# A fused attention and expert kernel on one core: another table of places for its planner, zero transfers set free, and 24 more idle products

## The chip, the cores and the metric

The kernel runs on one core of one Trainium2 chip. The metric is device time in microseconds (us), as the median of several executions. The engines are named as in the profile: PE (TensorE, matrix products; PEld is its weight load), DVE (VectorE), ACT (ScalarE), POOL (GpSimd) and SP (SyncE, which here only issues DMAs; SPq and ACTq are the DMA queues that SP and ACT feed).

## What is computed

Eight batches of 512 rows of 128 numbers are normalised. One branch is attention with 16 heads of 8, rope, and a mask that lets a page of 32 rows see its own and earlier pages. The other is a mixture of eight experts, of which each row takes two. The product of both is added to the input.

```python
def reference(...):
    xn = _layernorm(x, axis=-1)
    s = _L0_attn_ref(xn, wq, w_down, wk_up, wv_up, wo)
    g = _silu(_L0_ffn_ref(xn, rw1, rb1, rw2, rb2, ew1, eb1, ew2, eb2))
    return x + s * g

def _L0_attn_ref(x, wq, w_down, wk_up, wv_up, wo):
    q = (x @ wq).reshape(B, T, H, D)
    lat = x @ w_down
    k, v = (lat @ wk_up).reshape(B, T, H, D), (lat @ wv_up).reshape(B, T, H, D)
    q, k = _apply_rope(q, cos, sin), _apply_rope(k, cos, sin)
    scores = jnp.einsum('bqhd,bkhd->bhqk', q, k) * scale
    scores = jnp.where(pages[None, :] <= pages[:, None], scores, min)
    return jnp.einsum('bhqk,bkhd->bqhd', softmax(scores), v).reshape(B, T, E) @ wo

def _L0_ffn_ref(x, ...):
    logits = jax.nn.silu(t @ rw1 + rb1) @ rw2 + rb2
    w = softmax(logits of the two largest, others -inf)
    eh = jax.nn.silu(jnp.einsum('td,edh->teh', t, ew1) + eb1[None])
    return t + jnp.einsum('te,ted->td', w, jnp.einsum('teh,ehd->ted', eh, ew2) + eb2[None])
```

## The kernel before

The work is cut into steps, each written kind(b, n): a kind, a batch or burst b and a number n. Attention runs over 8 batches b and, within one, over 4 groups g of 4 heads. For a batch: x_cols(b, 1) turns the normalised rows into columns, proj(b, 0) and proj(b, 1) make queries and keys (PE L655, rope on DVE L1004 and L1005), split(b, 0) and split(b, 1) cut them into a high and a low part (DVE L1010 to L1018), SP writes them out (spread, L552 and L554) and reads them back by head (stack(b, g), L566 and L570). For a group six steps max(b, 6g + m) compute scores once to take row maxima (PE L699, DVE L1024 row_max), negate and neg_max turn the maxima round (DVE L1031, PE L706, ACT L871) and SP puts them into the query rows (neg, L575). Then six steps scores(b, 6g + e) compute the transposed scores (PE L717, L720, L721), ACT takes exponentials (L880), and pv(b, g) multiplies with the values (PE L735). out_rows, out_cols and project finish the batch.

The expert branch has a router for each batch (router, logits), and then once, for all rows: top (11 steps on DVE, L1069 to L1079), count (L1086 to L1095), ranks (PE L682 to L684, DVE L1102 to L1115) and places (DVE L1119 to L1128). Places says where in slot_rows each row goes. POOL then scatters the normalised rows there with 64 indirect DMAs (scatter, L1214), three to a chunk; a chunk also waits for a number of exponentials that paces it (L1212), which `AT["scatter"]` sets. slot_rows has been zeroed before that by five transfers from ACT's queue (zero, L841). SP loads the experts' tiles (load(burst, tile), L587 the weights, L589 the rows), four tiles to a burst; the first load waits for all 64 scatters. For each of ten bursts PE does slots_in (L771), layer1 (L780) and layer2 (L790), with ACT's silu between them, and SP stores the result (L595). POOL gathers the results back with 64 indirect DMAs (gather, L1227), also paced by exponentials: the first one waits for scores(6, 1). DVE combines them (combine, L1154), ACT takes the silu (gate, L918), and DVE makes the result (L1168, L1169), which SP stores (L617).

The order of the steps on every engine is no part of the code that runs: `agenda()` lists all steps with a place (a number on a scale of groups, from the table `AT`), a cost and what they must come after, and `program()` walks through that list and gives every engine, again and again, the step that could start first among the next `LOOK` ones. It also gives each PE step its banks of the accumulator `ring` (8 banks). Every engine then takes its steps strictly in that order, and waits on semaphores for what a step needs. So one number of the table can move steps on all engines. The products in question are in max_scores: ahead of the very first maximum PE multiplies ones with ones (idle_products), into a bank that is overwritten.

## Time and profile before

| | us |
|---|---|
| median of 3 runs | 465.45 (465.31 to 466.11) |
| the profiled execution | 466.11 |
| its span, first to last instruction | 464.0 |
| PE busy | 426.3 (92%) |
| DVE busy | 347.9 (75%) |
| ACT busy | 303.2 (65%) |
| POOL busy | 147.8 (32%) |

The span is that of one execution taken by the profiler. Busy time of PE is from modelled ends of pipelined matmuls. A line number names a line of the kernel; a row that groups several instructions ends in their count (x4). A bracket at the end of a row says how long the engine stood idle before it and what ended that.

### The profile page before, as it was taken

How to read it: one execution, taken by the hardware profiler on the slowest of the kernel's cores; microseconds unless marked ns; L12 is line 12 of the kernel's file. 1: busy time of each engine (PE TensorE's matmuls, PEld its weight loads, DVE VectorE, ACT ScalarE, POOL GpSimd, SP SyncE). 2: the span in 40 equal slices, each digit the busy share in tenths (PEclk: the TensorE clock that was granted, in tenths of full speed). 3: DMA queues.
4: the chain of work that ended last, by engine and by line, in shares of the span. 5: the costliest groups of instructions: out<-in, count | busy, mean ns of one | idle time of the engine just before them, and what ended most of it. 6: DMA issues, size and time to landing. Idle time of an engine off the chain costs nothing.

```text
span 464.0 us, 8155 instructions
## 1 busy us (share of the span) xinstructions
PE 426.3 (92%) x2991; PEld 309.7 (67%) x2991; DVE 347.9 (75%) x658; ACT 303.2 (65%) x464; POOL 147.8 (32%) x171
## 2 busy tenths in 40 slices
PE   8489987999999998999999999999999998999773
PEld 6276754585567565778789787779786675565442
DVE  5999997899897898555935655754475977988784
ACT  7813575646557663777777787767896655646782
POOL 4087000077777770000000000000000177777760
PEclk9779999999999999999999999999999998999959
DMA  6842795324643336768775666775724395343361
GB/s 189 218 137 66 222 411 180 106 86 151 207 140 122 106 107 184 224 169 238 200 212 160 182 167 179 227 213 155 216 55 136 110 300 169 89 123 90 109 184 47
DMA packets 70896, 76.41 MB, mean 165 GB/s; under 512 B 10760, under 2 KB 48776, under 8 KB 70344
## 3 DMA queue, kind: packets, MB, share of 16 engines
q1 hardware_dynamic: 59840, 59.75, 44.5%
q0 software_dynamic: 4096, 8.40, 6.3%
q10 hardware_dynamic: 6920, 7.74, 5.1%
q8 instruction: 24, 0.39, 0.4%
q14 instruction: 16, 0.13, 0.1%
HBM read 44.40 MB, written 33.56 MB: 168 GB/s over the span
## 4 chain that ended last, share of the span: by engine, by line
PE 58%; DVE 11%; POOL 10%; DMA 6%; issue 5%; ACT 5%; SPq 2%; ACTq 0%; POOLq 0%; DVEq 0%
PE ring L735 10%; PE ring L699 10%; PE ring L717 7%; PE ring L790 7%; PE ring L780 6%; DVE row_max L1024 6%; POOL slot_rows L1214 6%; POOL pair_in L1227 5%; ACT probs L880 3%; PE ring L631 2%; PE ring L720 2%; ACT k_head L848 2%; DMA pair_in<-y_rows,place 2%; DMA q_stack<-rows 2%; PE ring L721 2%
## 5 line engine op out<-in xcount | busy, mean ns | idle before, releaser
L1024 DVE TENSOR_REDUCE row_max<-ring 128x4 f32<-128x512 f32 (+2 forms) x192 | 192.2, 1040 | 54.0 <-PE ring L699 52.9
L880 ACT ACTIVATE probs<-ring 128x768 f32<-128x768 f32 (+1 forms) x192 | 161.2, 882 | 58.8 <-PE ring L717 44.2
L1227 POOL DMA_INDIRECT pair_in<-y_rows,place x64 | 61.8, 966 | 215.8 <-ACT probs L880 197.9
L699 PE MATMUL ring<-k_head,q_stack 108*128 108x512 f32 (+1 forms) x352 | 113.3, 412 | 6.3 <-DVE row_max L1024 3.1
L1214 POOL DMA_INDIRECT slot_rows<-xn,place x64 | 62.3, 973 | 67.9 <-DVE place L1124 48.7
L717 PE MATMUL ring<-q_stack,k_head 128*128 128x512 f32 (+1 forms) x256 | 76.3, 400 | 7.8 <-DMA q_stack<-rows 4.8
L735 PE MATMUL ring<-probs,v_cols 128*32 128x512 f32 (+3 forms) x1024 | 77.7, 445 | 3.0 <-ACT probs L880 2.9
L699 PEld LDWEIGHTS ring<-k_head,q_stack 108*128 108x128 f32 x352 | 59.3, 192 | 24.0 <-DVE row_max L1024 8.3
L735 PEld LDWEIGHTS ring<-probs,v_cols 128*32 128x32 f32 x1024 | 30.5, 111 | 50.2 <-issue 38.3
L717 PEld LDWEIGHTS ring<-q_stack,k_head 128*128 128x128 f32 x256 | 44.0, 193 | 25.3 <-DMA q_stack<-rows 7.1
L887 ACT COPY o_cols<-ring 128x512 f32<-128x512 f32 x32 | 18.7, 586 | 50.0 <-PE ring L735 49.7
L720 PE MATMUL ring<-q_stack,k_head 128*128 128x256 f32 x128 | 37.8, 317 | 0.6 <-DVE row_max L1024 0.3
L780 PE MATMUL ring<-slots_t,area 128*128 128x256 f32 x156 | 36.6, 385 | 1.0 <-DVE row_max L1024 0.9
L790 PEld LDWEIGHTS ring<-area,work 128*128 128x128 f32 x312 | 36.3, 192 | 0.6 <-issue 0.2
L790 PE MATMUL ring<-area,work 128*128 128x128 f32 x312 | 36.6, 275 | 0.0
L912 ACT ACTIVATE work<-ring,area 128x256 f32<-128x256 f32 x78 | 30.6, 474 | 9.1 <-PE ring L780 9.0
L1142 DVE TENSOR_TENSOR work<-ring,area 128x256 f32<-128x256 f32 x39 | 14.7, 419 | 28.3 <-PE ring L790 28.2
L721 PE MATMUL ring<-q_stack,k_head 128*128 128x256 f32 x128 | 33.7, 286 | 0.0
L780 PEld LDWEIGHTS ring<-slots_t,area 128*128 128x128 f32 x156 | 28.8, 190 | 7.2 <-DVE row_max L1024 1.8
L807 ACT ACT_TABLE_LOAD x25 | 32.1, 1283 | 0.4
L720 PEld LDWEIGHTS ring<-q_stack,k_head 128*128 128x128 f32 x128 | 24.7, 193 | 7.7 <-ACT probs L880 2.5
L721 PEld LDWEIGHTS ring<-q_stack,k_head 128*128 128x128 f32 x128 | 24.8, 194 | 0.8 <-issue 0.2
(140 smaller groups left out, 444.7 us busy)
## 6 DMA issues: line engine op xcount, KB each, us to landing
area<-w_pack SPq DMA_DIRECT2D x39, 321.0 KB, 2.9
q_stack<-q_rows SPq DMA_DIRECT2D x32, 192.0 KB, 2.9
k_head<-k_rows SPq DMA_DIRECT2D x128, 48.0 KB
area<-slot_rows SPq DMA_DIRECT2D x39, 128.0 KB, 3.1
y_rows<-work SPq DMA_DIRECT2D x39, 128.0 KB, 2.6
q_rows<-roped_hi SPq DMA_DIRECT2D x16, 256.0 KB, 3.0
k_rows<-roped_hi SPq DMA_DIRECT2D x16, 256.0 KB, 3.2
slot_rows<-pair_in ACTq DMA_DIRECT2D x4, 1024.0 KB, 8.7
```

The lines of the kernel that those rows point to most:

```text
L699: last = mm(ps[:, k, 0:each * width].rearrange("p (c w) -> p c w", c=each), q_stack[0:MAX0, g, i * P:(i + 1) * P], k_head[0:MAX0, r:r + ea ...
L717: last = mm(ps[:, r, j * P:T], k_head[:, h, j * P:(j + 1) * P], q_stack[:, g, j * P:T], start=True, stop=True)
L720: mm(ps[:, r, 0:2 * P], k_head[:, h, 3 * P:T], q_stack[:, g, 2 * P:T], start=True, stop=True)
L721: last = mm(ps[:, r, 2 * P:T], k_head[:, h, 2 * P:3 * P], q_stack[:, g, 2 * P:T], start=True, stop=True)
L735: last = mm(ps[32 * r:32 * r + 32, 0, dst:T], v_cols[:, tile, GH * g + r, :], probs[:, g % 2, r, src:src + T - dst], start=(tile == 0), st ...
L780: last = mm(ps[:, c % 2, f * ROWS:(f + 1) * ROWS], w_ring[:, BURST * (burst % 2) + c, f * P:(f + 1) * P], slots_t[:, c * ROWS:(c + 1) * RO ...
L790: last = mm(ps[:, 0, (c % 2) * ROWS + a * E:(c % 2) * ROWS + (a + 1) * E], hidden[:, c, f, a * P:(a + 1) * P], w_ring[:, BURST * (burst % ...
L807: activation(table_out[:, loads[0]:loads[0] + 1], table_in[:], func)
L880: activation(probs[:, g % 2, 2 * half:2 * half + 2, OFFSET[j] + lo:OFFSET[j] + T], ps[:, :, lo:T], ACT.Exp, scale=SCALE).then_inc(exp_done, 1)
L1024: reduce(row_max[:, g, i, heads[0]:heads[-1] + 1].rearrange("p (a c) -> p a c", c=each), ps[:, :, 0:each * (i + 1) * P].rearrange("p a (c ...
L1214: G.indirect_dma_start(slot_rows, bass.IndirectOffsetOnAxis(ap=place[:, which, t:t + 1], axis=0), xn[:, t, :], None).then_inc(scattered, 16)
L1227: G.indirect_dma_start(pair_in[:, b % 2, which, t * E:(t + 1) * E], None, y_rows, bass.IndirectOffsetOnAxis(ap=place[:, which, at:at + 1], ...
```

## The change

Three things differ. The table of places has other numbers and the planner looks at 20 steps instead of 28. The five zero transfers need not follow an exponential any more. And idle_products issues 32 products instead of 8.

```diff
-AT = dict(proj=(-1.705, -1.775, -0.507, 1.423, 1.822, -1.165), router=(-0.253, 0.217), max=-1.399, max_step=0.106, neg=-1.08,
-          pv=1.167, stats=-9.37, route=2.82, scatter=5 / 3, burst=(13.864, 0.98), load=-3.182, gather=24)
-LOOK, DRIFT = 28, 0.02
+AT = dict(proj=(-1.842, -1.366, -0.718, 1.634, 2.068, -1.321), router=(-0.035, 0.157), max=-1.409, max_step=0.122, neg=-1.15,
+          pv=0.674, stats=-9.37, route=2.181, scatter=8 / 3, burst=(11.72, 1.005), load=4.58, gather=24)
+LOOK, DRIFT = 20, 0.02
...
     for k in range(NZERO):
-        add(0.1 + 0.2 * k, "act", ("zero", k, 0), 0.7, (("act", ("scores", 0, 2 * k)), 0))
+        add(0.1 + 0.2 * k, "act", ("zero", k, 0), 0.7)
...
                 if b == m == 0:
-                    idle_products(ps[:, 0, 0:P], 8)
+                    idle_products(ps[:, 0, 0:P], 32)
```

On DVE, batch 0, where the ranks are made ready. Before, the ranks (L1102) stand behind a split of batch 2, five maxima, the weights and a negation:

```order
L1010 TENSOR_TENSOR rope_t<-rope_t,turn 128x512
L1011 TENSOR_TENSOR rope_t<-rope_t 128x512
L1016 CAST roped_hi<-rope_t 128x512
L1018 TENSOR_TENSOR roped_lo<-rope_t,roped_hi 128x512
L1024 TENSOR_REDUCE row_max<-ring 128x4
L1024 TENSOR_REDUCE row_max<-ring 128x2 x3
L1133 TENSOR_SCALAR pair_w<-top 128x32
L1134 TENSOR_SCALAR pair_w<-top 128x32
L1024 TENSOR_REDUCE row_max<-ring 128x2
L1031 TENSOR_SCALAR neg_max<-row_max 128x16
L1032 SCALAR_TENSOR_TENSOR neg_max<-row_max,neg_max 128x16
L1102 COPY work<-ring 128x256
```

Now they come right behind the count (L1095) and three maxima:

```order
L1095 TENSOR_SCALAR before<-lane,lane_of 128x128
L1024 TENSOR_REDUCE row_max<-ring 128x4 x2
L1024 TENSOR_REDUCE row_max<-ring 128x2
L1102 COPY work<-ring 128x256
L1103 COPY per_e<-ring 128x8
```

The split, both rope steps of batch 2, gap and weights, and max(1, 1) to max(1, 5) now follow the places, while the other maxima of batch 0, max(1, 0) and a negation stand between ranks and places.

On PE, the first step of the first burst of experts (L771, slots_in(0, 0)). Before it stands in the third group of batch 3, behind scores(3, 11):

```order
L706 MATMUL ring<-ident,neg_max 32x128
L720 MATMUL ring<-q_stack,k_head 128x256
L721 MATMUL ring<-q_stack,k_head 128x256
L720 MATMUL ring<-q_stack,k_head 128x256
L721 MATMUL ring<-q_stack,k_head 128x256
L699 MATMUL ring<-k_head,q_stack 128x384 x2
L771 MATMUL ring<-ident,area 128x128 x8
L699 MATMUL ring<-k_head,q_stack 128x384 x2
L699 MATMUL ring<-k_head,q_stack 128x512 x4
L780 MATMUL ring<-slots_t,area 128x256 x8
```

Now it stands right behind scores(2, 23), the last of batch 2:

```order
L699 MATMUL ring<-k_head,q_stack 128x512 x2
L720 MATMUL ring<-q_stack,k_head 128x256
L721 MATMUL ring<-q_stack,k_head 128x256
L720 MATMUL ring<-q_stack,k_head 128x256
L721 MATMUL ring<-q_stack,k_head 128x256
L771 MATMUL ring<-ident,area 128x128 x8
L699 MATMUL ring<-k_head,q_stack 128x384 x4
L699 MATMUL ring<-k_head,q_stack 128x512 x2
L780 MATMUL ring<-slots_t,area 128x256 x8
```

All ten bursts move up by about one batch of attention, and pv(2, 2) stands ahead of the first one. Further down pv(5, 3), values(6, 0) and max(6, 10) come ahead of scores(6, 1), for which the gather waits.

On SP, the first loads of expert tiles (L587, L589). Before, attention's transfers stand between them:

```order
L587 DMA area<-w_pack 128x642
L589 DMA area<-slot_rows 128x2x128
L575 DMA q_stack<-rows 8x4x128
L586 TENSOR_LOAD tile_e
L586 ISA x2
L587 ISA
L587 DMA area<-w_pack 128x642
L589 DMA area<-slot_rows 128x2x128
L566 DMA q_stack<-q_rows 96x512
L570 DMA k_head<-k_rows 24x512 x4
L552 DMA k_rows<-roped_hi 16x8x512 x2
L554 DMA k_rows<-roped_lo 16x8x512
```

Now the eight loads of bursts 0 and 1 stand in one row behind neg(2, 3), and stack(3, 2) and neg(3, 0) follow them:

```order
L570 DMA k_head<-k_rows 24x512 x4
L575 DMA q_stack<-rows 8x4x128
L586 TENSOR_LOAD tile_e
L586 ISA x2
L587 ISA
L587 DMA area<-w_pack 128x642
L589 DMA area<-slot_rows 128x2x128
L586 TENSOR_LOAD tile_e
L586 ISA x2
L587 ISA
L587 DMA area<-w_pack 128x642
L589 DMA area<-slot_rows 128x2x128
```

On ACT zero(0) to zero(3) now follow router(0, 0) and zero(4) follows x_cols(1, 0); before, the five stood between the exponentials of batch 0.

## Rows read from the trace of the kernel before

**Rows 1.** Busy us by stretch: PE, PEld, DVE, ACT, POOL, clock, DMA share, GB/s.

```profile
29.00:366.30 337.30, 326.23 (x2319) 241.14 (x2318) 248.85 (x420) 226.00 (x356) 76.33 (x94) 1.00 0.57 169
...
168.90:366.30 197.40, 192.73 (x1414) 151.98 (x1406) 123.01 (x200) 144.02 (x236) 3.48 (x4) 1.00 0.62 177
...
200.00:340.00 140.00, 139.67 (x1036) 113.57 (x1037) 79.90 (x132) 107.14 (x178) 0.00 (x0) 1.00 0.67 189
...
29.80:91.80 62.00, 56.93 (x358) 37.95 (x361) 56.28 (x116) 34.96 (x53) 13.23 (x31) 1.00 0.59 193
```

**Rows 2.** The chain that ended last, in order: start us, us, what.

```profile
172.34 4.30 DMA slot_rows<-xn,place
...
449.94 2.83 DMA pair_in<-y_rows,place
452.79 1.15 DVE xn L1154 x4
```

**Rows 3.** Timeline of the start: start us, us, engine, line, operation, tiles, count.

```profile
25.61 3.76 PE L631 MATMUL ring<-ones 128*128 128x128 f32 x16
29.02 2.54 PE L699 MATMUL ring<-k_head,q_stack 108*128 108x512 f32 x9
...
29.83 5.82 DVE L1024 TENSOR_REDUCE row_max<-ring 128x4 f32<-128x512 f32 x6 [0.25 <-PE ring L699]
```

**Rows 4.** Stretches as in rows 1, for the clock (third number from the end).

```profile
17.00:29.00 12.00, 8.91 (x34) 7.58 (x35) 11.52 (x56) 6.80 (x12) 4.36 (x3) 0.50 0.65 199
...
388.00:391.50 3.50, 3.50 (x10) 2.83 (x11) 2.81 (x3) 1.40 (x2) 2.66 (x3) 0.56 0.73 207
```

**Rows 5.** Timeline of DVE up to the places.

```profile
75.21 0.69 DVE L1024 TENSOR_REDUCE row_max<-ring 128x4 f32<-128x512 f32 x1 [2.06 <-PE ring L699]
...
76.11 0.68 DVE L1010 TENSOR_TENSOR rope_t<-rope_t,turn 128x512 f32<-128x512 f32 x1
...
78.69 4.08 DVE L1024 TENSOR_REDUCE row_max<-ring 128x4 f32<-128x1024 f32 x4
82.69 0.17 DVE L1133 TENSOR_SCALAR pair_w<-top 128x32 f32<-128x32 f32 x1
...
83.68 1.23 DVE L1024 TENSOR_REDUCE row_max<-ring 128x2 f32<-128x1024 f32 x1 [0.74 <-PE ring L699]
...
88.05 0.73 DVE L1004 STREAM_SHUFFLE rope_t<-ring 128x512 f32<-128x512 f32 x1
...
89.27 0.41 DVE L1119 TENSOR_TENSOR work<-work,per_e 128x256 f32<-128x256 f32 x1
...
91.29 0.20 DVE L1124 CAST place<-place_f 128x64 int32<-128x64 f32 x1
```

**Rows 6.** Timeline of POOL, the first and the last of 64 scatters.

```profile
91.80 1.24 POOL L1214 DMA_INDIRECT slot_rows<-xn,place  x1 [48.69 <-DVE place L1124]
...
172.34 0.96 POOL L1214 DMA_INDIRECT slot_rows<-xn,place  x1 [0.30 <-issue]
```

**Rows 7.** Timeline of SP's queue, the first expert loads.

```profile
177.72 0.39 SPq L587 DMA_DIRECT2D area<-w_pack  x1
178.16 0.43 SPq L589 DMA_DIRECT2D area<-slot_rows  x1
179.36 0.37 SPq L587 DMA_DIRECT2D area<-w_pack  x1
```

**Rows 8.** DMA issues on the page: tiles, queue, count, KB each, us to landing.

```profile
area<-slot_rows SPq DMA_DIRECT2D x39, 128.0 KB, 3.1
...
slot_rows<-pair_in ACTq DMA_DIRECT2D x4, 1024.0 KB, 8.7
```

**Rows 9.** Timeline of PE: pv(2, 2), and scores(6, 0) with scores(6, 1).

```profile
166.74 2.36 PE L735 MATMUL ring<-probs,v_cols 128*32 128x512 f32 x32
...
365.39 1.08 PE L717 MATMUL ring<-q_stack,k_head 128*128 128x512 f32 x4
```

**Rows 10.** Timeline of POOL, the first of 64 gathers.

```profile
368.78 1.00 POOL L1227 DMA_INDIRECT pair_in<-y_rows,place  x1 [195.49 <-ACT probs L880]
```

## The prediction

> **What bounds the kernel now.** I read the busy shares by stretch first [rows 1]. From 29.0 to 366.3 us TensorE (PE) is busy 326.2 of 337.3 us, and from 200 to 340 us, where attention and the expert products run together, 139.7 of 140. VectorE (DVE) is full only at the start: 56.3 of 62.0 us between 29.8 and 91.8. So PE is the bound almost everywhere, with 11.1 us of waits to win before 366 us. The chain of waits [rows 2] shows a second thing that the shares hide: it runs through GpSimd (POOL) twice, 0.96 us at a time. The scatter of the rows ends at 172.3 us, with 4.3 us for its last DMA; the gather ends at 449.9 us, 2.8 us later the last combine starts at 452.8, and the output follows to 464.0. Whatever starts those two trains late moves all that hangs on their ends.
>
> **The 24 added products.** Sixteen matmul records (8 fp32 products, two records each) start at 25.61 us and the first max scores follow at 29.02: 0.213 us a record [rows 3]. That is at half clock (1.2 GHz); the stretch 17 to 29 us shows 0.50, and from 29 us on 1.00 [rows 4, 1]. Now 64 records stand there. PE is as busy before them as it was, so I let the clock rise at about 30.0 us again: 4.4 us at 0.213 carry 20.6 records, the other 43.4 take half of 0.213, 4.6 us, and max scores start at 34.65, 5.6 us later. At half clock throughout it would be 39.3, at full clock from the first record 32.4; I take the middle, since the full clock of the row begins where I put it. Do they hide behind something? DVE's constants and the first copy end just before 29.8 and DVE then starts on the first maximum at 29.83 without a pause [rows 3]; the diff gives it nothing else to do before it. Its first maximum moves to about 35.1 (0.45 after the matmul at full clock instead of 0.8), and so does all behind it.
> The notes argue for such products: the Trainium skill, TensorE: Matmul & The Clock Gate (What's actually happening), says that PE's default is the throttled clock and that activity releases it. By that rule the larger batch protects the clock; in this trace eight products were followed by full clock up to 366 us at least, so the rule has nothing to add to the sum.
>
> **Zeros, earlier.** ScalarE (ACT) issues four of the five zero transfers right after the first router activation instead of between the exponentials of batch 0. Four of 1 MB with 8.7 us to landing [rows 8] now run beside the first stack loads; those are needed only at 34.65, so the added products cover them. Without that cover I would price them at one landing, up to 8.7 us, on the first maximum. What they free is the stretch around 60 us: DVE waits 2.06 us at 75.2 for a stack load [rows 5]. I take that wait as gone. The Trainium skill, DMA: Bandwidth & Descriptors (Issuing engines are not separate DMA queues), says that transfers started by different engines end up on the same 16 engines and interleave, which speaks against moving them onto the first stack loads; the first stack was there by 29.0; 8.7 us on top is 37.7, so the sum by that rule would be 3 us more than mine.
>
> **Ranks and places, earlier.** The scatter cannot start before the places are converted (91.29 us, then POOL at 91.80) [rows 5, 6]. DVE spends 62.0 us from its first maximum to there. The new order puts behind the places what stood before them: a rope split (76.11 to 78.69, 2.6), five maxima (78.69 to 82.7 and 1.2 at 83.68: 5.3), two rope pairs at 1.2 (88.05 to 89.27), and 0.7 of small ones (a negation, gap and weights, under 0.2 each): 11.0 in all. The waits of 2.06 and 0.74 go with them [rows 5]. The other 2.9 us of waits and links I keep, as PE must still feed seven maxima and the ranks. So 62.0 - 11.0 - 2.8 = 48.2, and the scatter starts at 35.1 + 48.2 = **83.3** (82 if PE feeds DVE without a gap, 85 if the exponential that paces chunk 0, now the ninth pair instead of the sixth, is late). That is 8.5 us earlier than before, though it would be 14 without the products.
>
> **The scatter's train.** Its 64 DMAs take 172.34 - 91.80 = 80.5 us from first to last [rows 6]. No pacing shows in that row (0.96 busy, 0.30 between), and attention goes faster than the chunks, so it stays 80.5. SyncE (SP) issued the first expert load at 177.72, 5.4 after the last scatter [rows 7]. The next load follows 1.64 later; four make 4.9, the last slot transfer is issued 0.44 into its load and lands in 3.1 [rows 7, 8]: 8.5. From the scatter's start to the first burst's inputs it is 80.5 + 5.4 + 8.5 = 94.4 us. Before, SP broke the four loads up with attention's transfers and the burst stood 27 us further down in PE's order; now the loads stand in a row, and slots_in(0) comes directly after the last scores of batch 2.
> So the inputs are there at 83.3 + 94.4 = **177.7**.
>
> **When PE gets there.** Before, PE was done with those scores and the pv(2,2) behind them, which now stands ahead, at 169.0 [rows 9]. Taking the rows from 29.0 to 366.3 and from 168.9 to 366.3 apart [rows 1], PE worked 133.5 and waited 6.4 us from 29.0 to 168.9. It restarts at 34.65, so it gets there at 168.2 if nothing waits and 174.5 if all waits stay; with the 2.1 at 75 us and some others gone, about 171. PE takes its queue in order, and behind slots_in stand maxima that it could do. It stops there for **6.7 us**. SP is held by the same wait; behind its load stand stack(3,2) and the negated maxima of batch 3, which PE asks for only after the burst, so this costs nothing more if 8 loads of 1.64 (13 us) are out by 183 and PE's burst ends near 187.
>
> **From there to the gather.** The work from 168.9 to 366.3 was 192.7 us of 197.4 [rows 1]. The gather's first DMA goes out at 368.78, after the exponential whose scores end at 366.4 (I cut at 366.3) [rows 9, 10]. The new order puts pv(5,3), values(6) and one maximum ahead of those scores, 3.6 us (2.3 as in the 32-record row, 0.9, 0.4). So 177.7 + 192.7 + 3.6 = 374.0 with no wait left. An idle PE loses its clock: from 388.0 us, where it had waited for DVE, it ran 3.5 us at 0.56 [rows 4]. I add half of 3.5, 1.7 us: **375.7**, 9.4 later than before.
>
> **The end.** From those scores to the end it was 97.7 us, and the gather sets it: 64 DMAs from 368.78 to 449.94, 2.8 to land, the last combine, and behind it on DVE the last output rows [rows 2, 10]. None of that is changed. PE is 3.6 us further on by then, but DVE's order holds combine(0) and waits for the gather. So 464.0 + 9.4 = 473.4. The profiled execution took 466.11 for a span of 464.0, and the median is 0.66 below that one: 473.4 + 2.1 - 0.66 = **474.9 us**.
>
> **Rivals.**
> 1. PE never waits (the other side). If the expert inputs are there when PE comes, at 171 or before, PE runs from 34.65 through all its work: 34.65 + 326.2 + 3.6 = 364.5 for the scores that start the gather, 1.8 earlier than before, 463.6 us. It decides at a scatter start of 76.6 us or earlier (171 less 94.4). For it speaks that the order was planned as if the loads were there; against it the 80.5 us of POOL and the products, which push DVE. With half of the 11.1 us of waits kept it is 469.1 already.
> 2. The batch is cheaper than I say or DVE's list shorter: full clock from the first record (2.2 us less), a scatter at 82 (1.3 less) and no clock loss (1.7): 469.7.
> 3. The stop costs more than its length. In the stretch 17 to 29 us the half clock lasted 12 us and more after a wait at the start [rows 4]; 12 us at half are 6 lost instead of 1.7: 479.2. The same price comes from SP: the negated maxima of batch 3 land after PE's burst, some 2 us a burst for the first two or three.
>
> **How the numbers follow.** My case with its small errors (471 to 478) gets 0.67; rival 2 and what lies between (468 to 471) 0.12; rival 3 (478 to 481) 0.11; the no-wait case 0.10, split by how many waits it keeps: 0.04 faster, 0.04 within 0.2%, 0.02 slower. 0.2% is about what a measurement of this kernel can tell from no change. Range 468.5 to 480.5.
>
> **What would show it.** Right: the first max scores near 34.7 and DVE's first maximum near 35.1; first scatter DMA near 83, last near 164; first expert load near 169; PE idle some 7 us ahead of the first L771, which starts near 178, with a half-clock stretch after it; first gather DMA near 378, and the span 95 us longer than that. Wrong: no wait of PE ahead of L771, or a scatter start under 77 us; a gather that starts before 370; an end that is not tied to the gather.

## The result, and the profile after

| | before | after |
|---|---|---|
| median, measured side by side | 465.38 (462.84 to 466.11, 4 runs) | 487.99 (481.49 to 489.99, 4 runs) |
| ratio after to before, 95% interval | | 1.044 (1.036 to 1.053) |
| the profiled execution and its span | 466.11, 464.0 | 486.89, 484.7 |
| PE busy | 426.3 (92%) | 436.8 (90%) |
| DVE, ACT, POOL busy | 347.9, 303.2, 147.8 | 347.8, 302.3, 146.6 |

The kernel after ran 21 times in all, from 481.5 to 494.2 with a median of 489.9, and the ratio is taken over its five fast runs (within 1.5% of the fastest), the others counting as slow. By the medians of the table the kernel became slower by 22.6 us. The forecast was slower by 9.5, with a range that ended at 480.5. DVE, ACT and POOL do the same work. PE's extra 10.5 us are 5.5 of products (9.21 against 3.76) and, for the most part, matmuls that ran at half clock.

The stretches of the kernel after, with the columns of [rows 1]; the clock is the third number from the end:

```profile
36.87:174.47 137.60, 133.23 (x911) 88.93 (x911) 123.63 (x218) 81.16 (x120) 68.02 (x77) 1.00 0.44 134
180.72:386.72 206.00, 201.04 (x1449) 157.52 (x1450) 126.53 (x203) 144.24 (x236) 0.00 (x0) 0.98 0.55 160
174.47:180.72 6.25, 0.00 (x1) 0.04 (x1) 0.67 (x1) 0.81 (x1) 0.00 (x0) 0.65 0.90 269
17.00:30.00 13.00, 9.79 (x40) 8.46 (x41) 11.91 (x55) 6.92 (x12) 5.56 (x3) 0.52 0.97 359
...
176.60:186.80 10.20, 6.08 (x20) 5.54 (x21) 3.47 (x4) 2.50 (x3) 0.00 (x0) 0.51 0.96 285
244.80:248.20 3.40, 3.40 (x18) 3.40 (x18) 0.63 (x2) 1.30 (x2) 0.00 (x0) 0.53 0.00 0
200.00:340.00 140.00, 135.77 (x969) 108.96 (x971) 78.23 (x126) 103.36 (x171) 0.00 (x0) 0.99 0.63 182
```

Up to the first burst of experts PE does what it did before: 133.2 us of work in 137.6 (133.5 before, the difference of two rows of [rows 1]). Then it stands still for 6.25 us. From 200 to 340 us, where it was idle for 0.3 of 140 us before, it is now idle for 4.2. And it has two new stretches at half clock. Most of its idle time between the first burst and the gather, 4.2 of 5.0 us, is for negated maxima, small transfers that SP issues (us in total, times, longest):

```profile
PE ring L717 <- DMA q_stack<-rows: 4.2, 4, 2.3
```

The start, PE's and DVE's timeline (to be read beside [rows 3]) and SP's queue:

```profile
25.73 9.21 PE L631 MATMUL ring<-ones 128*128 128x128 f32 x64
36.87 1.87 PE L699 MATMUL ring<-k_head,q_stack 108*128 108x512 f32 x8 [1.93 <-issue]
```

```profile
37.37 3.55 DVE L1024 TENSOR_REDUCE row_max<-ring 128x4 f32<-128x512 f32 x4 [8.00 <-PE ring L699]
```

```profile
26.00 0.34 SPq L566 DMA_DIRECT2D q_stack<-q_rows  x1
26.38 6.38 SPq L570 DMA_DIRECT2D k_head<-k_rows  x4
```

The products end at 34.9, as priced, but the first max scores stand 1.9 us longer: the four transfers of keys that they need took SP 6.38 us to issue (1.61 before), and began 2.3 us later, at a DMA share of 0.97. The releaser reads "issue" because PE's wait is one for several transfers; what ended it is read from SP's queue.

The places on DVE, then the scatter and the first loads on POOL and SP (beside [rows 5], [rows 6] and [rows 7]), and PE's stop:

```profile
85.05 0.20 DVE L1124 CAST place<-place_f 128x64 int32<-128x64 f32 x1
```

```profile
86.24 1.24 POOL L1214 DMA_INDIRECT slot_rows<-xn,place  x1 [43.84 <-ACT probs L880]
...
168.25 0.96 POOL L1214 DMA_INDIRECT slot_rows<-xn,place  x1 [0.31 <-issue]
```

```profile
171.56 0.39 SPq L587 DMA_DIRECT2D area<-w_pack  x1
172.00 0.42 SPq L589 DMA_DIRECT2D area<-slot_rows  x1
...
176.76 0.44 SPq L589 DMA_DIRECT2D area<-slot_rows  x1
```

```profile
174.19 0.28 PE L721 MATMUL ring<-q_stack,k_head 128*128 128x256 f32 x1
180.72 1.94 PE L771 MATMUL ring<-ident,area 128*128 128x128 f32 x8 [6.25 <-DMA area<-slot_rows]
```

The scatter's first DMA follows the end of the places by 0.99 us, where it was 0.31 before, and its releaser is now an exponential: the eighteenth, which the new pacing asks for, ended at 85.31.

Below is the wait in the middle, on PE and on SP. SP issues eight transfers of expert tiles and stack(4, 1) before neg(3, 3), the small transfer for which PE stands still at scores(3, 18):

```profile
243.67 0.74 PE L717 MATMUL ring<-q_stack,k_head 128*128 128x512 f32 x2 [2.30 <-DMA q_stack<-rows]
244.24 5.36 PE L790 MATMUL ring<-area,work 128*128 128x128 f32 x32
```

```profile
237.62 0.44 SPq L589 DMA_DIRECT2D area<-slot_rows  x1
238.10 0.46 SPq L566 DMA_DIRECT2D q_stack<-q_rows  x1
238.61 1.61 SPq L570 DMA_DIRECT2D k_head<-k_rows  x4
240.26 0.77 SPq L575 DMA_DIRECT2D q_stack<-rows  x1
```

The end: the gather's first and last DMA (beside [rows 10] and [rows 2]), then DVE's combine and PE's last group:

```profile
388.57 0.99 POOL L1227 DMA_INDIRECT pair_in<-y_rows,place  x1 [219.36 <-ACT probs L880]
...
470.04 1.11 POOL L1227 DMA_INDIRECT pair_in<-y_rows,place  x1 [0.30 <-issue]
```

```profile
472.80 2.31 DVE L1154 SCALAR_TENSOR_TENSOR xn<-pair_in,pair_w,xn 128x128 f32<-128x128 f32 x8 [1.74 <-DMA pair_in<-y_rows,place]
```

```profile
467.62 4.50 PE L735 MATMUL ring<-probs,v_cols 128*32 128x512 f32 x32 [1.22 <-ACT probs L880]
472.82 3.68 PE L747 MATMUL ring<-ident,o_cols 128*128 128x128 f32 x16 [0.71 <-ACT o_cols L887]
```

The prediction's chain against what was measured, as points in time of the span:

| step | before | predicted | measured | miss of this step |
|---|---|---|---|---|
| first maximum on DVE | 29.8 | 35.1 | 37.4 | +2.3 |
| scatter starts | 91.8 | 83.3 | 86.2 | +0.7 |
| slots_in(0, 0) runs | 193.6 | 177.7 | 180.7 | +0.1 |
| scores(6, 1) done | 366.5 | 375.7 | 386.7 | +8.0 |
| end of the span | 464.0 | 473.4 | 484.7 | +0.3 |

So two steps failed, the first and above all the fourth. The execution's other parts (2.2 us around the span, and a median 1.1 above the profiled run) make the last 1.9 us of the miss in the median.

### The profile page after: what moved, and what is told of

It reads as the page before. It is cut to its first block, busy times and chain, and to the rows that moved or that the text cites. A ratio compares the mean times of both kernels' runs of the same rounds, so it can differ in the third digit from the quotient of the medians.

```text
span 484.7 us, 8251 instructions
## 1 busy us (share of the span) xinstructions
PE 436.8 (90%) x3039; PEld 318.6 (66%) x3039; DVE 347.8 (72%) x658; ACT 302.3 (62%) x464; POOL 146.6 (30%) x171
## 4 chain that ended last, share of the span: by engine, by line
PE 65%; ACT 10%; DMA 7%; DVE 6%; SPq 6%; issue 3%; ACTq 1%; POOL 1%; DVEq 0%
PE ring L735 12%; PE ring L699 11%; PE ring L717 8%; PE ring L790 8%; ACT probs L880 7%; DMA q_stack<-rows 6%; PE ring L780 4%; PE ring L747 3%; DVE row_max L1024 3%; PE ring L631 3%; PE ring L720 2%; PE ring L721 2%; ACT k_head L848 2%; PE ring L771 2%; SPq L570 2%
## 5 line engine op out<-in xcount | busy, mean ns | idle before, releaser
L699 PE MATMUL ring<-k_head,q_stack 108*128 108x512 f32 (+1 forms) x352 | 112.0, 407 | 3.6 <-issue 1.9
L717 PE MATMUL ring<-q_stack,k_head 128*128 128x512 f32 (+1 forms) x256 | 78.8, 404 | 13.4 <-DMA q_stack<-rows 11.6
L717 PEld LDWEIGHTS ring<-q_stack,k_head 128*128 128x128 f32 x256 | 42.3, 194 | 32.6 <-DMA q_stack<-rows 14.7
L1142 DVE TENSOR_TENSOR work<-ring,area 128x256 f32<-128x256 f32 x39 | 14.8, 420 | 36.9 <-PE ring L790 36.6
L720 PE MATMUL ring<-q_stack,k_head 128*128 128x256 f32 x128 | 38.9, 325 | 1.1 <-ACT probs L880 0.6
L790 PEld LDWEIGHTS ring<-area,work 128*128 128x128 f32 x312 | 37.9, 199 | 0.9 <-ACT work L912 0.3
L790 PE MATMUL ring<-area,work 128*128 128x128 f32 x312 | 38.2, 282 | 0.0
L721 PE MATMUL ring<-q_stack,k_head 128*128 128x256 f32 x128 | 33.8, 286 | 0.0
L720 PEld LDWEIGHTS ring<-q_stack,k_head 128*128 128x128 f32 x128 | 24.6, 192 | 10.2 <-ACT probs L880 5.9
L721 PEld LDWEIGHTS ring<-q_stack,k_head 128*128 128x128 f32 x128 | 24.8, 194 | 2.2 <-issue 0.9
```

The source lines that it names most:

```text
L699: last = mm(ps[:, k, 0:each * width].rearrange("p (c w) -> p c w", c=each), q_stack[0:MAX0, g, i * P:(i + 1) * P], k_head[0:MAX0, r:r + ea ...
L717: last = mm(ps[:, r, j * P:T], k_head[:, h, j * P:(j + 1) * P], q_stack[:, g, j * P:T], start=True, stop=True)
L720: mm(ps[:, r, 0:2 * P], k_head[:, h, 3 * P:T], q_stack[:, g, 2 * P:T], start=True, stop=True)
L721: last = mm(ps[:, r, 2 * P:T], k_head[:, h, 2 * P:3 * P], q_stack[:, g, 2 * P:T], start=True, stop=True)
L790: last = mm(ps[:, 0, (c % 2) * ROWS + a * E:(c % 2) * ROWS + (a + 1) * E], hidden[:, c, f, a * P:(a + 1) * P], w_ring[:, BURST * (burst % ...
```

## The experiments

All times below are medians in us, of 4 executions where nothing else is said, beside the kernel before on the same chip. Four series were run, one to a chip; in them the kernel before gave 466.33, 466.91, 465.44 and 465.72. Its own median thus moves by 1.5 us from one to the next, and ratios are the safer numbers. Steps are moved by this function, which edits the finished order of one engine (it makes line numbers 9 to 12 higher):

```python
def shift(engine, steps, behind):
    order = [s for s in ORDER[engine] if s not in steps]
    at = order.index(behind) + 1
    ORDER[engine] = order[:at] + steps + order[at:]
```

### The start: products and zeros, apart and together

Kernel after, 8 products:

```diff
-                    idle_products(ps[:, 0, 0:P], 32)
+                    idle_products(ps[:, 0, 0:P], 8)
```

> The kernel after, with 8 idle products in place of 32; order and the early zeros stay. In the trace of after the 64 records ended at 34.9 us, but the first max scores began at 36.9, and SP's queue took 6.4 us over the second stack's four transfers while the zeros ran. Theory A (the zeros hold the first stack loads): the products end near 29.5, PE then waits for k_head, and the first max scores still start between 34 and 36.9; the time falls by 3 us at most. Theory B (the products alone set the start): the first max scores start near 31, and all that follows (scatter, first L771, end) comes 5 to 6 us sooner, so 480 to 483 us.

487.35 (483.94 to 490.02), ratio 1.044 (1.037 to 1.050). PE's timeline:

```profile
25.68 3.76 PE L631 MATMUL ring<-ones 128*128 128x128 f32 x16
36.52 2.26 PE L699 MATMUL ring<-k_head,q_stack 108*128 108x512 f32 x5 [7.09 <-DMA q_stack<-q_rows]
```

The products are gone and the first max scores come only 0.35 us earlier: PE now waits 7.09 us for the stack. The 24 products cost nothing while the zeros are where they are. In this pair of executions they even kept the clock up: behind the wait of 7.09 us five records of max scores take 2.26 us here, at half clock, where eight took 1.87 in the kernel after.

```profile
36.52:40.10 3.58, 3.58 (x10) 2.99 (x11) 2.61 (x3) 0.00 (x0) 3.58 (x10) 0.50 0.61 167
```

Kernel after, zeros in the quieter stretch behind them, 32 products:

```diff
+shift("act", [("zero", 0, 0), ("zero", 1, 0)], ("x_cols", 1, 0))
+shift("act", [("zero", 2, 0)], ("x_cols", 3, 0))
+shift("act", [("zero", 3, 0)], ("x_cols", 5, 0))
+shift("act", [("zero", 4, 0)], ("x_cols", 7, 0))
```

> The kernel after with its 32 products and its order, the five zero transfers alone moved down on ACT: behind x_cols(1,0), x_cols(3,0), x_cols(5,0) and x_cols(7,0), which lie near 39 to 56 us, where the DMA engines were nearly idle. Theory A (zeros held the stack loads): the first max scores start at 34.9 instead of 36.9, scatter and first L771 come 2 us sooner, the span falls by about 2 us. Theory B (something else, such as the products' own end, sets 36.9): the start stays at 36.9 and the time is the same.

485.82 (483.96 to 487.13), ratio 1.041 (1.035 to 1.046). The products took 9.51 us and the max scores followed at 35.16, without a wait (34.65 was predicted for this). It is the price of the products as the prediction had it. SP's first stack went out at 23.6, and its four transfers took 1.61 us to issue again, so the delay at the start was the zeros'. In the time the gain is not clear: the interval overlaps that of the kernel after.

Both edits together, which leaves the new order alone:

> The kernel after with 8 products and with the zeros moved down as in the run before: what is left of the change is its order. If products and zeros are the two covers of each other, the first max scores start near 29.3 us as before the change, 7.6 sooner than after; scatter near 79, first L771 near 173.5 to 174.5. PE then gets there about 7 us sooner too, so the stop of some 6 us stays, and the end comes 7 to 8 us sooner than after: 479 to 481 us, still 13 us behind the kernel before. If the start is made up elsewhere, the end moves by less than 3 us.

480.36 (478.64 to 483.65), ratio 1.030 (1.024 to 1.036). The first max scores are back at 28.89 (29.02 before), the scatter starts at 79.0. In this series the zeros alone cost 7.0 us (487.35 - 480.36) and the products alone 5.5 (485.82 - 480.36). Both together were not run in it, but they move the first max scores by 8.0 us and not by the sum of the two (36.87 against 28.89), so each hides behind the other. The order alone costs 14.0 us (480.36 - 466.33).

Kernel before with 32 products:

```diff
-                    idle_products(ps[:, 0, 0:P], 8)
+                    idle_products(ps[:, 0, 0:P], 32)
```

> The kernel before with 32 idle products and nothing else. By my prediction's pricing the first max scores move from 29.0 to 34.6 or 34.9 us (no zeros in the way here), and with them DVE's chain, the scatter (97.5 instead of 91.8) and the first burst. 5 to 6 us on the time: 470.5 to 471.5. The rival, that the products fit into slack of a PE that waits 11 us before 366 us anyway, gives 466 to 468.

470.57 (470.04 to 471.66), ratio 1.009 (1.004 to 1.013). The products alone are worth 4 us here. The first max scores came at 33.6 instead of 29.0, and the end came 4.2 us later by the medians, 4.4 by the spans: next to nothing of it is taken up behind the start.

### The stop ahead of the first burst

Kernel after with 56 of the 64 scatters, which leaves out the last eight and with them some rows of the experts' input:

```diff
-                for t, which in (divmod(k, 2) for k in chunk_of(c)):
+                for t, which in (divmod(k, 2) for k in chunk_of(c) if k < 56):
...
-                    sp.wait_ge(scattered, 16 * 2 * BT)
+                    sp.wait_ge(scattered, 16 * 56)
```

> The kernel after with 56 of its 64 scatter DMAs: the last eight are left out (so two of the routed row tiles of every eight pairs at the end never reach their slots), and SP's first load waits for 56. It takes 8 x 1.26 = 10.1 us out of the scatter's train. Theory A (the train holds PE): first load near 161.5 instead of 171.6, the expert inputs are there by 171 and the first L771 follows the scores of batch 2 at 174.6 without the wait of 6.2 us; no half-clock stretch 176.6 to 186.8, whose part under work is worth 2.9. So 9.1 us off the start of the gather and the span: 475 to 476 us of span, 477 to 478 of time. Theory B (PE finds its 6 us of slack again later, since it waits for other things): the end moves by less than 3 us.

479.51 (475.81 to 483.48), ratio 1.027 (1.017 to 1.036), span 476.6: 8.1 us less than the kernel after. Slots_in(0, 0) runs at 173.5 without a wait, and no stretch at half clock follows. In this execution the first max scores came 0.8 us earlier than in the kernel after, so the stop and its half clock are worth some 7.3 of the 20.7 us by which the spans differ. But PE's way from slots_in(0, 0) to the end of scores(6, 1) still takes 205.3 us.

The same edit on the order alone:

> The kernel after with 8 products, the zeros in the quiet stretch of ACT's list, and 56 of the 64 scatters (the last eight are left out, so some rows of slot_rows stay zero). This is the order alone, without its stop. Theory A (the order's loss is the stop ahead of slots_in(0, 0), 7.6 us, its half clock, 2.5, and the 3.6 us of other work that now stands ahead of scores(6, 1)): no wait ahead of slots_in(0, 0), scores(6, 1) end at 380.0 - 7.6 - 2.5 = 370 (before 366.5), span 468. Theory B (the new order loses in other places too, such as the wait ahead of scores(3, 18), which grows when PE comes there sooner): scores(6, 1) end at 373 or later, span 471 or more.

471.65 (469.23 to 475.0), ratio 1.016 (1.011 to 1.021), span 467.4, against 478.2 for the order alone. Scores(6, 1) end at 370.1, where 370 was expected. Even without its stop the new order is slower than the old one: 3.4 us by the spans of the two profiles (this profile was of the fastest of its four runs), 6.2 by the medians. Its row for the stretch:

```profile
166.69:370.08 203.39, 197.89 (x1451) 154.96 (x1450) 127.10 (x204) 145.12 (x238) 0.00 (x0) 0.99 0.56 161
```

5.5 us of waits stand in it. They do not come from the stop.

Kernel after, with products in the stop to keep PE at work:

```diff
+                if burst == 0:
+                    ps = take(pe, ("slots_in", burst, n))
+                    idle_products(ps[:, 0, 0:P], 28)
                 for k in tiles_of(burst):
                     pe.wait_ge(w_in_ring[k % W_RING], 32 * (k // W_RING) + 32)
-                ps = take(pe, ("slots_in", burst, n))
+                if burst:
+                    ps = take(pe, ("slots_in", burst, n))
```

> The kernel after with 28 idle products on PE ahead of its wait for the inputs of slots_in(0, 0), into the bank that slots_in then overwrites: 56 records, 6.0 us at full clock, for a stop of 6.2. Theory A (the half clock of 176.6 to 186.8 is the stop's, 5.8 us of it under work): no half-clock stretch there, slots_in(0, 0) where it was, near 181, and scores(6, 1) end at 387.0 - 2.9 = 384, span 482 (481.8 with its scatter as before). Theory B (the clock falls there for another reason, or the products do not hold it): a half-clock stretch within 170 to 190, the products take up to 12 us, and span 485 or more.

488.12 (483.68 to 490.0), ratio 1.046 (1.038 to 1.053): no gain. The windows show why:

```profile
176.00:182.60 6.60, 5.68 (x51) 5.49 (x51) 0.10 (x1) 0.27 (x1) 0.00 (x0) 1.00 0.95 285
182.60:192.00 9.40, 9.37 (x61) 8.53 (x62) 7.51 (x12) 7.12 (x13) 0.00 (x0) 1.00 0.63 177
243.50:250.30 6.80, 5.90 (x25) 5.71 (x26) 0.75 (x2) 2.81 (x4) 0.00 (x0) 0.50 0.29 80
```

The half clock behind the stop is gone (1.00 in both windows), so it was the idle PE's doing. But at scores(3, 18) PE then waited 2.9 us, and the half clock there lasted 6.8 us instead of 3.4. From slots_in(0, 0) to the end of scores(6, 1) 206.0 us passed, as in the kernel after. What the clock gives at one stop it can lose at the next.

### The waits for small transfers on SP's queue

Kernel after, neg(3, 3) ahead of the loads of burst 4:

```diff
+shift("sp", [("neg", 3, 3)], ("stack", 4, 0))
```

> The kernel after with one transfer moved in SP's order: neg(3,3) stands ahead of the loads of burst 4 instead of behind them and stack(4,1). In after PE waits 2.3 us at scores(3,18), 243.9 us, for the landing of that transfer, and shows half clock from 244.8 to 248.2, worth 1.7. Theory A (SP's queue behind a load is what I left out of the sum): both go, the gather starts 4.0 us sooner and the span is 480.7. Theory B (another wait takes its place, such as the bank of a maximum or a later load): less than 1.5 us.

488.48 (484.09 to 491.54), ratio 1.044 (1.035 to 1.053): no gain. The wait of 2.3 us is gone, but one of 2.5 stands 4 us further on, at proj(5, 1), with a half clock from 249.5 to 252.9. DVE's timeline names its cause:

```profile
247.37 1.42 DVE L1151 TENSOR_TENSOR work<-ring,area 128x256 f32<-128x256 f32 x4 [8.81 <-DMA y_rows<-work]
```

SP had to wait for neg(3, 3)'s maxima (it went out at 232.5), so loads, stack(4, 1) and the store of burst 2's results all left 1.4 to 2.2 us later (0.6 of it is that of the whole stretch). DVE could not overwrite `work` before they were stored, and PE wanted the banks that DVE was to empty.

Kernel after, stack(4, 1) behind neg(3, 3) and the store instead of ahead of them:

```diff
+shift("sp", [("stack", 4, 1)], ("store_rows", 2, 0))
```

> The kernel after with stack(4, 1) on SP behind store_rows(2, 0) instead of ahead of neg(3, 3): its five transfers take SP 2.1 us, so neg(3, 3) goes out at 238.1 instead of 240.3, and the store of burst 2 at 239 instead of 241. Theory A (the wait of 2.3 us ahead of scores(3, 18) is this place in SP's queue and nothing else): the wait is 0.2 or less, the half clock of 244.8 to 248.2 is gone too (1.7), nothing else waits in its place before 260, scores(6, 1) end at 383, span 481. Theory B (another transfer of SP is then late, as when neg(3, 3) stood ahead of the loads): the wait goes, but one of 1 us or more stands before 260, span 484 or more.

485.88 (484.77 to 492.0, 5 executions), ratio 1.044 (1.038 to 1.050). PE's timeline:

```profile
245.33 0.74 PE L726 MATMUL ring<-q_stack,k_head 128*128 128x512 f32 x2 [1.16 <-DMA q_stack<-rows]
...
317.07 0.73 PE L726 MATMUL ring<-q_stack,k_head 128*128 128x512 f32 x2 [2.01 <-DMA q_stack<-rows]
```

The wait was halved, not removed, and the same wait one batch later, at scores(4, 18), was 2.0 instead of 1.1, with a half clock of 3.4 us behind it. (The profiled execution was the slowest of the five, mostly by its start, where the first max scores came at 38.4.) The stretch took 205.0 us. By their ratios neither run differs from the kernel after, but the intervals are too wide to show the 4 us that were hoped for; it is the traces that show the wait coming back elsewhere.

Beside each other, from slots_in(0, 0) to the end of scores(6, 1), by the traces:

| kernel | us | longest wait of PE in it, us | half clock in it |
|---|---|---|---|
| before (from 168.9, 3.6 us less work) | 197.4 | 1.6 | none |
| after | 206.0 | 2.3 | 9.2 us |
| order alone | 205.0 | 2.3 | 8.3 us |
| after, 56 scatters | 205.3 | 3.0 | 6.8 us |
| order alone, 56 scatters | 203.4 | 3.4 | 3.4 us |
| after, neg(3, 3) earlier | 205.0 | 2.5 | 6.6 us |
| after, stack(4, 1) later | 205.0 | 2.0 | 7.3 us |
| after, products in the stop | 206.0 | 2.9 | 6.8 us |

PE's idle time in this stretch is 5.0 us in the kernel after and 4.5 to 6.2 in all twelve kernels with the new order. Each row is one execution, so differences of 1 us in the first column say little.

### The end

Kernel after, the six fetches of x behind neg(6, 3) on SP, since scores(6, 6) had waited 3.3 us and ran only at 398.5:

```diff
+shift("sp", [("fetch", b, 0) for b in range(6)], ("neg", 6, 3))
```

> The kernel after with its first six fetches (2.5 MB for the final sum) moved in SP's order from around neg(6,1) to behind neg(6,3). In after PE waits 3.3 us at scores(6,6), 398.8 us, for the transfer of the negated maxima, which runs beside these fetches, and then has 3.4 us of half clock. Theory A (the gather's train sets the end): that wait goes, PE is up to 5 us ahead, but the last combine still starts 84.5 us after the first gather, and the span changes by less than 1.5 us. Theory B (PE's own chain sets the end and the gather only keeps it company): the span falls by 4 to 5 us.

487.63 (483.93 to 489.52), ratio 1.045 (1.037 to 1.053). That wait went, and at 428.4 PE waited 4.7 us. From the gather's start to combine(7) it was 84.65 us, against 84.2 in the kernel after.

Kernel after, the gather paced eight pairs of exponentials earlier:

```diff
-                pool.wait_ge(exp_done, 2 * paced(3 * AT["gather"] + c) + 2)
+                pool.wait_ge(exp_done, 2 * paced(3 * AT["gather"] + c - 8) + 2)
```

> The kernel after with the gather paced eight exponential pairs earlier (first DMA at the latest of scores(5,17) and the stored results, some 360 us instead of 388.6); no order changes. Theory A (the gather's train sets the end): the last combine may come sooner, but only until PE's last pv, whose end at 472.4 us lies 0.7 us before it: 1 to 1.5 us off the span, and more only if earlier gathers also take waits of DVE out. Theory B (the gather is the only bound of the end): combine(7) moves up by as much as double buffering allows, some 4 us, and the span with it.

484.19 (482.48 to 486.9), ratio 1.040 (1.033 to 1.047). POOL's timeline:

```profile
361.20 0.99 POOL L1227 DMA_INDIRECT pair_in<-y_rows,place  x1 [192.17 <-ACT probs L880]
...
406.58 0.94 POOL L1227 DMA_INDIRECT pair_in<-y_rows,place  x1 [25.37 <-DVE xn L1154]
...
467.26 1.11 POOL L1227 DMA_INDIRECT pair_in<-y_rows,place  x1 [0.31 <-issue]
```

The train started 27.4 us earlier and ended 2.8 earlier. In the middle it stood 25.4 us for DVE's combine, which frees `pair_in`. Then both ends were close again: combine(7) at 470.1, and pv(7, 3) of PE done at 467.2. The span was 482.6, 2.1 us shorter.

Both edits together:

> The kernel after with both: the six fetches of x on SP behind neg(6, 3), and the gather paced eight pairs of exponentials earlier. Alone the one left the span at 486.1, the other gave 482.6, with the gather done some 20 us before its combine's time. Theory A (in the tail PE is bound as well as the gather, so each alone shows nothing or little): together they give the wait of 3.3 us ahead of scores(6, 6) and its half clock back, combine(7) near 465, span 477 to 479. Theory B (PE's tail is set by what SP must move in it, at whatever place): span 482 to 483, and the wait shows up elsewhere.

489.85 (489.37 to 490.81), ratio 1.053 (1.049 to 1.057): no gain, and slower than the earlier gather alone (the intervals do not meet), though scores(6, 1) ended 1.3 us later already in the profiled execution. PE waited 4.79 us at 430 for a negation that stood behind the fetches, and POOL's last gather DMA went out at 471.5 all the same. So in this end PE with what SP brings it seems to stand as close to the last instruction as the gather does; the three runs suggest it and do not prove it.

### One part of the change that pays

Kernel before, its order and its 8 products, with the five zeros moved by the four lines of the second experiment:

> The kernel before, its order and its 8 products, with the five zero transfers on ACT behind x_cols(1, 0), x_cols(3, 0), x_cols(5, 0) and x_cols(7, 0), where its DMA engines are at a share of 0.01 to 0.5. It tests the part of the change that sets the zeros free without the rest. Theory A (the zeros between the exponentials of batch 0 cause the wait of 2.1 us ahead of max(1, 0)): that wait is gone, max(1, 0) starts near 72.7, scatter near 90, span 462 to 463. Theory B (DVE, full up to there, sets the places): the wait is gone but the scatter stays within 0.5 us of 91.8, span 464.

463.46 (462.41 to 466.07, 10 executions) against 465.44 (464.14 to 468.19, 19 executions), ratio 0.996 (0.994 to 0.998). The wait of 2.06 us of [rows 5] is gone: PE's max(1, 0) starts at 72.3 instead of 74.7, POOL's scatter at 89.5 instead of 91.8, and the span ended at 462.8. Scores(6, 1) were done 3.6 us earlier, at 362.9, and only 1.2 us of that reached the end. The row is that of [rows 1] for the start, with 1 us more at its end:

```profile
29.00:92.00 63.00, 60.22 (x389) 40.24 (x389) 58.85 (x122) 35.93 (x55) 16.04 (x32) 1.00 0.61 194
```

Its interval lies below 1, so this small gain is real; it is the only kernel here of which that holds.

The same with the gather paced four pairs earlier:

> The same with the gather paced four pairs earlier. Theory A (the gather sets the end of the kernel before, PE some 3 us behind it): gather starts at 357 to 362, the chain at the end runs through PE, span 459 to 461. Theory B (the earlier gather slows attention, whose transfers it meets, by as much as it wins): span 463 or more.

464.44 (461.7 to 468.51, 10 executions), ratio 0.997 (0.994 to 1.000). The gather started 8.6 us earlier than in the last kernel and combine(7) came 1.2 earlier (449.0); the medians show no gain.

## Why the prediction was wrong

**What held.** PE as the bound with two trains of POOL beside it; the direction, by the mechanism that was named (PE reaches the first burst before its rows are there); the price of the products, 9.2 us for 64 records (9.0 by the working, 20.6 records at 0.213 and the others at half of it); and the stop of 6.7 us, measured 6.25 (PE came 3.5 us later than forecast, the inputs 3.0, both pushed by the start). DVE's way of 48.2 us from its first maximum was right too: places end at 85.25, and with the 0.31 us to POOL of before that is 48.2. The 0.7 us that the scatter was later are the pacing exponential's, which the prediction had named as the other bound.

**What was partly luck.** The train from scatter to slots_in(0, 0) was forecast at 94.4 us and took 94.5, but its parts missed and made up for each other. The scatters took 82.0 us instead of 80.5, as POOL waited 1.57 for an exponential ahead of the fourth, where the prediction had no pacing. The first load followed the last scatter after 3.3 instead of 5.4. From there to slots_in(0, 0) it was 9.2 instead of 8.5. The end, 97.7 us from scores(6, 1), took 98.0, but it is less fixed than that: in the other kernels of the first three groups of experiments the same stretch took 97.2 to 100.5 us.

**Zeros: "so the added products cover them" (+2.3 us).** Of the 2.3 us 1.9 are PE's wait behind the products and 0.3 the products themselves. The prediction took the stack loads as covered, since they are needed only at 34.65, without a row for how late they would land. It had a figure against that, a landing of 8.7 us behind the old stack (37.7), 3 us beyond the products' end, and did not use it. Four transfers of 1 MB were in flight together, and they slowed two things in a row: the spread of the queries and keys, so that SP issued the first stack 2.3 us later, and then the issue of that stack itself (6.38 us for four transfers instead of 1.61). The Trainium skill, DMA: Bandwidth & Descriptors (Issuing engines are not separate DMA queues), says that transfers of different engines interleave on the same 16 engines; it was weighed against this term, with the 37.7. PE's row has 36.9, so the trace agrees with the page. The rest of the forecast's reasoning on the zeros was right, as the kernel before with moved zeros shows: the wait of 2.06 us was theirs.

**"So 177.7 + 192.7 + 3.6 = 374.0 with no wait left" (+8.0 us with the clock).** This is the step that put the time outside the range. The 192.7 and 3.6 were right: 201.0 us of work were measured, of which 4.6 are half of the two stretches of half clock (5.8 us of the first and 3.4 of the second under work), and 201.0 - 4.6 is 196.4, against 196.3. But the row for before held 197.4 us of time for its 192.7 of work, and the 4.7 us of waits in it were dropped without a reason, while DVE's links of 2.9 us in the same prediction were kept. Measured were 5.0, and 4.2 of them wait for negated maxima in SP's list. With 4.7 kept the sum gives 479.6, and with the start's 2.3 it gives 481.9. That the 4.7 would have fitted so well is in part luck: 3.1 of them stood between 168.9 and 193.6 us, ahead of the old place of the first burst, and they are not the waits of the kernel after, whose longest is at 243.7. The experiments on single waits (neg(3, 3), stack(4, 1)) each removed or halved one, and got back 1 us of the stretch at most: SP issues everything in one row, and what was moved forward there held up something else that PE wanted. Shown is that PE's idle time came to 4.5 to 6.2 us in all twelve kernels with the new order, stop or no stop. Which change of SP's list would really lower it was not found and stays open, and so does which numbers of the table, or the shorter look ahead of the planner, make these waits: they were not tried apart.

**The clock (+2.9 of those 8.0).** The prediction added 1.7 us for one stop. Measured were 2.9 behind the stop of 6.25 us, and 1.7 more behind the wait of 2.3 us. The Trainium skill, TensorE: Matmul & The Clock Gate (What's actually happening), says that the array runs throttled by default and that activity releases it. The run with products in the stop agrees: the stretch at half clock behind it disappeared. The 24 products at the start did not bring full clock forward by much: the first stretch at half clock ends at 29.5, where it ended at 30.0 before. They shortened PE's wait for the zeros, and behind the 1.9 us that were left of it PE ran at full clock, where behind the 7.1 us of the kernel with 8 products it ran at half. That is no sure gain: in four other kernels with 32 products this wait was 2.7 to 5.4 us, with half clock behind it.

**The rivals.** The third, that the stop costs more than its length, was the nearest (479.2): it named half clock and late negated maxima, but put them right behind the first burst and not 60 us on. The second, a cheaper start and no clock loss (469.7), met none of its three conditions: the products ended at 34.9 and not near 32.4, the scatter started at 86.2 and not 82, and the clock took 4.6 us. That PE never waits fell with its own condition: the scatter started at 86.2, not at 76.6 or earlier, and 79.0 with the start restored.

**What the change is made of.** Going by the ratios 1.044 (after), 1.030 (order alone), 1.016 (order alone without its stop) and 1, each of the three parts is about a third: the start 1.4%, the stop with its half clock 1.4%, the rest of the order 1.6%, or some 7 us each. By the spans of the profiled executions (484.7, 478.2, 467.4, 464.0) they are 6.5, 10.8 and 3.4. By the median of all 21 executions the kernel after stands at 1.053, and the start at 2.3%. So the start costs some 6.5 to 10 us, and how the rest divides between stop and order is known to some 4 us.

## What to carry to other kernels

When a stretch is carried over from one profile to the next, carry over its time and not its busy time: take waits out one by one, each with a reason, and let the others stand. Here an engine that takes its work in order and is fed by one queue found new ones in place of the old in every variant. Two delays that cover one another are both there: undo each alone, and both together, before calling one free. And a step that several trains feed gains nothing by standing earlier in one engine's list; its place follows from the slowest train, which here starts 94.5 us ahead of it.

## What had not been expected of the hardware

- The issue of four small transfers on SP's queue took 6.38 us instead of 1.61 while another queue's 4 MB were in flight (DMA share 0.97). An issuing engine is held up too, not only the landing.
- The half clock behind a stop runs in stretches of different length: 3.4 us behind a wait of 2.3, 10.2 with a stop of 6.25, but 6.8 with one of 6.9 (kernel after with 8 products), and 6.8 behind one of 2.9. The wait ahead of scores(3, 18) cost 1.7 us of clock in one kernel and 3.0 in a nearly equal one.
- The kernel after varied from 481.5 to 494.2 from run to run, before from 462.4 to 469.9 over all series. The profiled runs differ in the same way, at the start (first max scores at 36.1 to 38.4 where the zeros are early) and in how long each half-clock stretch is.
